# Cross-attention and mixture kernel: the folded matrix made and read by halves of its channel groups

## The chip, the cores and the metric

The kernel runs on one core of one Trainium2 chip. The metric is the device time of one execution in microseconds (us). Before the change it is 1835.5 us, the median of three runs (1834.83 to 1835.59).

## The reference

Two layers with a residual each, over 32 batches of 128 rows and 1024 columns (for the attention, 128 channels and 1024 positions). All in float32.

```python
# attention, per batch: x_ = layernorm(x), 8 heads of 64
q = softmax(Wq @ x_, over a head's 64 channels) * 64**-0.5
k, v = split(Wkv @ context);  k = softmax(k, over the 1024 positions)
ctx = einsum('bhdn,bhen->bhde', k, v)
out = einsum('bhde,bhdn->bhen', ctx, q)
out = Wout @ out + b_out
x = x + (out - mean) * rsqrt(var + 1e-05) * g      # over the 128 channels
# feed-forward, xf = layernorm(x) by row: 64 experts of rank 16, the best 16
scores = xf @ Wr.T;  gates = softmax(top_k(scores, 16))
h = einsum('nd,krd->nkr', xf, A)
x = x + einsum('nkr,kdr->nd', h * G[:, :, None], B) * 2.0
```

## The kernel before

The program has two stages. Stage one computes the attention for all 32 batches and writes it to a DRAM tensor; stage two adds it, normalises, and runs the experts, one batch after the other. This case is about stage one, which ends some 1060 us into the span.

Every float32 product is made of three: each operand is split in a high part (the value rounded to the fp32r type) and a low part (value minus high part), and `split_products` (lines 50 to 54) multiplies high by high, high by low and low by high into one PSUM sum. The high part is a copy on ScalarE, the low part a subtraction on VectorE or GpSimd.

Stage one is a software pipeline over steps `s`. In step `s`, TensorE makes keys (`K0` to `K3`) and queries (`Q0` to `Q3`) of batch `s`, transposes keys (`KT`) and queries (`QT`) of batch `s - 1` and adds up its weighted sums and its output; the last quarter of the output (`add_output(s - 2, 3)`) falls into the next step. It never makes `v`: the kernel first sums keys times context (`add_weighted`, four calls, into `acc[:, 0]`), which gives a 128x512 matrix `t`. It then multiplies `t` with the folded weights `z` (value and output projections in one), in `fold`: for each of the four channel groups `j` (two heads of 64 each) three products of 256 columns. The result in PSUM, `folded`, has for each group the two heads side by side. `folded_hi(b, h)` on ScalarE copies head `h` (64 partitions) of all four groups to `m_hi`, `folded_lo(b, h)` on VectorE subtracts it to give `m_lo`; the shape of each is 64x512. `add_output(b, j)` multiplies group `j` of `m_hi` and `m_lo` with the transposed queries `q_hi`, `q_lo` (`qh`, `ql` in the trace) and sums over the four groups in `acc`.

PSUM has four pairs of banks. Pair 3 is `acc`; the others are shared out by a fixed ring of jobs (`RING`, `PAIR`), and each job waits until the one before it in its pair is read (`wait_slot`, with `slot_read`). The fold is job `M0`, in pair 2; after it in that pair comes `QT2`.

Each engine runs its own list of work in order, written out in its `step` function; semaphores link them. Around the change:

- TensorE: `keys 2`, `fold`, `turn_query 1`, `queries 3`, `add_output 0`, `turn_query 2`, `keys 3`, `add_output 1`, `turn_query 3`, `add_output 2`, then in the next step `queries 0`, `turn_keys 0` and `1`, `add_output 3`, `keys 0`, `turn_keys 2`, `queries 1`, `add_weighted 0` and `1`, `turn_keys 3`, `keys 1`, `queries 2`, `turn_query 0`, `add_weighted 2` and `3`.
- ScalarE: `weighted_hi` (`t_hi`), `context_turned_hi`, `exp_keys 2` (`ek`, line 671), `folded_hi` twice (line 704), `query_hi 1` (`qh`, line 660), `norm_x` (`xn`, line 718), `x_hi` (`xn_hi`, line 724), `query_hi 2`, and on.
- VectorE: `weighted_lo` (`t_lo`), `min_keys 2` (`k_min`, line 946), `sum_queries 1`, `invert_sums 0` and `1` (`q_inv`, line 942), `folded_lo` twice (line 976), `query_lo 1` (`ql`, line 917), `max_queries 3` and on, without a gap in its list up to `min_keys 0` of the next step.
- GpSimd: `norm_queries 0` and `1` (`eq`, line 536), `x_lo` (`xn_lo`, line 530), `context_turned_lo` (`cT_lo`), `context_lo` (`ctx_lo`), `norm_queries 2`, and in the next step `keys_lo 0` and `1` (`kT_lo`, line 540), `norm_queries 3`, `keys_lo 2` and `3`.

`keys_lo` reads `kT_hi`, which ScalarE copies from the transposed keys; `add_weighted(b, i)` waits for `kT_lo` of its `i`. The first output product waits thus:

```python
pe.wait_ge(q_lo_ready, 4 * b + j + 1)
if j == 0:
    pe.wait_ge(m_lo_ready, 2 * b + 2)
    pe.wait_ge(t_lo_ready, b + 1)
```

Of the kernel before, what the change touches and what calls it, by code (L numbers as in the profile page):

```python
# [16 lines left out]
F32 = mybir.dt.float32  # L17
F32R = mybir.dt.float32r
ALU = mybir.AluOpType
# [6 lines left out]
HEADS, DH = 8, 64  # L26
# [11 lines left out]
def wait_for(eng, sem, value):  # L38

    if isinstance(value, int) and value <= 0:  # L40
        return
    eng.wait_ge(sem, value)
# [7 lines left out]
def split_products(pe, out, stat_hi, stat_lo, mov_hi, mov_lo, first, last):  # L50

    pe.matmul(out, stat_hi, mov_hi, start=first, stop=False)  # L52
    pe.matmul(out, stat_hi, mov_lo, start=False, stop=False)  # L53
    return pe.matmul(out, stat_lo, mov_hi, start=False, stop=last)  # L54
# [20 lines left out]
PER_BATCH = {"K": 4, "Q": 4, "KT": 4, "M": 1, "QT": 4}  # L75
# [15 lines left out]
def xattn_ffn(nc, x, context, Wq, Wkv, Wout, b_out, g, A, B, Wr, out):  # L91
# [4 lines left out]
    with ExitStack() as ctx:  # L96
        def at(name, unit, shape, dt=F32):

            return nc.alloc_sbuf_tensor_at(name, shape, dt, offset=MAP_FROM + int(unit * UNIT))
# [13 lines left out]
        def sem(name):  # L113
            return ctx.enter_context(nc.semaphore(name))
# [33 lines left out]
        m_hi, m_lo = at("m_hi", 50, [P, CH, P], F32R), at("m_lo", 50.5, [P, CH, P], F32R)  # L148
# [17 lines left out]
              for i, part in enumerate(("hi", "lo"))]  # L166
# [37 lines left out]
        t_part, m_made, o_part = sem("t_part"), sem("m_made"), sem("o_part")  # L204
# [4 lines left out]
        t_lo_ready, k_inv_ready, m_lo_ready = sem("t_lo_ready"), sem("k_inv_ready"), sem("m_lo_ready")  # L209
# [4 lines left out]
        cT_hi_ready, t_hi_ready, m_hi_ready, o_copied = (  # L214
            sem("cT_hi_ready"), sem("t_hi_ready"), sem("m_hi_ready"), sem("o_copied"))
# [9 lines left out]
        slot_read = {"K": k_exp, "Q": q_shifted, "KT": kT_copied, "M": m_lo_ready,  # L225
                     "QT": q_lo_ready}
# [4 lines left out]
        def flat(job):  # L231
            return slot(job).rearrange("p a b -> p (a b)")
# [4 lines left out]
        folded = flat("M0").rearrange("p (j h c) -> p j h c", j=CH, h=2)  # L237

        def on(kind, s, edge):

            return not edge or 0 <= s - DELAY[kind] < BATCHES

        def wait_slot(eng, job, s, edge):

            n, back = RING.index(job), 0
            while True:
                n -= 1
                if n < 0:
                    n, back = n + len(RING), back + 1
                if PAIR[RING[n]] != PAIR[job]:  # L250
                    continue
                kind, i = RING[n][:-1], int(RING[n][-1])
                if edge and s - back < 0:
                    return
                if edge and s - back == BATCHES and RING[n] in PLACES:
                    eng.wait_ge(w_lo_ready, PLACES.index(RING[n]) + 1)
                    return
                if on(kind, s - back, edge):
                    b = s - back - DELAY[kind]

                    wait_for(eng, slot_read[kind], 2 * b + 2 if kind == "M" else PER_BATCH[kind] * b + i + 1)
                    return

        def each_step(eng, step):
# [379 lines left out]
        def _(act):  # L644
# [49 lines left out]

            def weighted_hi(b):
                act.wait_ge(t_part, 4 * b + 4)
                wait_for(act, m_made, b)
                act.copy(t_hi[:, :], acc[:, 0]).then_inc(t_hi_ready, 1)

            def folded_hi(b, h):  # L700
                r = slice(h * DH, (h + 1) * DH)
                act.wait_ge(m_made, b + 1)
                wait_for(act, o_part, 4 * b)
                act.copy(m_hi[r, :, :], folded[r, :, h, :]).then_inc(m_hi_ready, 1)  # L704

            def negate_mean(b):
                act.wait_ge(x_mean_ready, b + 1)
# [93 lines left out]
            def last_step(s, par):  # L801
# [16 lines left out]
                norm_rows(0, 0)  # L818
                weight_hi(4)
                weighted_hi(LAST)  # L820
                weight_hi(5)
                folded_hi(LAST, 0)
                folded_hi(LAST, 1)
                act.wait_ge(b_placed, 16 * EXPERTS)
                load_raw(act, A_JOBS + 1)
# [8 lines left out]
            def step(s, par, edge):  # L834
# [35 lines left out]
                if KT:  # L870
                    weighted_hi(s - 1)
# [6 lines left out]
                if M:  # L878
                    folded_hi(s - 1, 0)
                    folded_hi(s - 1, 1)  # L880
# [20 lines left out]
        def _(dve):  # L901
# [68 lines left out]
                dve.wait_ge(t_hi_ready, b + 1)  # L970
                dve.tensor_tensor(t_lo[:, :], acc[:, 0], t_hi[:, :].bitcast(F32), ALU.subtract).then_inc(t_lo_ready, 1)

            def folded_lo(b, h):
                r = slice(h * DH, (h + 1) * DH)
                dve.wait_ge(m_hi_ready, 2 * b + h + 1)
                dve.tensor_tensor(m_lo[r, :, :], folded[r, :, h, :], m_hi[r, :, :].bitcast(F32),  # L976
                                  ALU.subtract).then_inc(m_lo_ready, 1)

            def turn_context(b, p):
                dve.wait_ge(blk_loaded[p], 16 * 8 * (b - p) + 256)  # L980
# [221 lines left out]
            def step(s, par, edge):  # L1202
# [61 lines left out]
                if M:  # L1264
                    folded_lo(s - 1, 0)
                    folded_lo(s - 1, 1)
# [19 lines left out]
        def _(pe):  # L1286
# [27 lines left out]
            def keys(s, par, i, edge):  # L1314

                wait_slot(pe, f"K{i}", s, edge)
                if i == 0:
                    pe.wait_ge(ctx_lo_ready, s + 1)
                    if edge and s == 0:
                        pe.wait_ge(qk_lo_ready, 2)  # L1320
                out = slot(f"K{i}")
                for n in range(2):
                    c = slice(n * BANK, (n + 1) * BANK)
                    last = split_products(pe, out[:, n], wk_hi[:, i * P:(i + 1) * P], wk_lo[:, i * P:(i + 1) * P],
                                          ctx_hi[par][:, c], ctx_lo[par][:, c], True, True)
                last.then_inc(k_made, 1)

            def queries(s, par, i, edge):

                wait_slot(pe, f"Q{i}", s, edge)  # L1330
                if i == 0:
                    pe.wait_ge(xn_lo_ready, s + 1)
                out = slot(f"Q{i}")
                for n in range(2):
                    c = slice((2 * i + n) * P, (2 * i + n + 1) * P)
                    last = split_products(pe, out[:, n], xn_hi[par][:, c], xn_lo[par][:, c],
                                          wq_hi[:, :], wq_lo[:, :], True, True)
                last.then_inc(q_made, 1)

            def turn_query(s, par, j, edge):  # L1340
                wait_slot(pe, f"QT{j}", s, edge)
                pe.wait_ge(q_normed, 4 * (s - 1) + 4)
                out = flat(f"QT{j}")
                for n in range(NCH):
                    last = pe.transpose(out[:, n * P:(n + 1) * P], eq[1 - par][:, n, j * P:(j + 1) * P], ident[:, :])  # L1345
                last.then_inc(q_turned, 1)
# [11 lines left out]
            def add_output(b, j):  # L1358

                pe.wait_ge(q_lo_ready, 4 * b + j + 1)  # L1360
                if j == 0:
                    if isinstance(b, int) and b >= LAST - 1:
                        pe.wait_ge(var_ready, b - LAST + 2)
                    pe.wait_ge(m_lo_ready, 2 * b + 2)
                    pe.wait_ge(t_lo_ready, b + 1)
                for n in range(2):
                    c = slice(n * BANK, (n + 1) * BANK)
                    last = split_products(pe, acc[:, n], m_hi[:, j, :], m_lo[:, j, :], q_hi[:, j % 2, c],
                                          q_lo[:, j % 2, c], j == 0, j == CH - 1)
                last.then_inc(o_part, 1)  # L1370
# [15 lines left out]
            def fold(s, edge):  # L1386

                wait_slot(pe, "M0", s, edge)
                pe.wait_ge(t_lo_ready, s - 1 + 1)
                for j in range(CH):  # L1390
                    out = flat("M0")[:, 2 * j * P:2 * (j + 1) * P]
                    c, z = slice(j * P, (j + 1) * P), slice(2 * j * P, 2 * (j + 1) * P)
                    last = split_products(pe, out, t_hi[:, c], t_lo[:, c], z_hi[:, z], z_lo[:, z], True, True)
                last.then_inc(m_made, 1)

            def weight_rows(n):
                pe.wait_ge(raw_loaded[RAW_SLOT[n]], raw_count(n))
# [127 lines left out]
            def step(s, par, edge):  # L1525
# [40 lines left out]
                if M:  # L1566
                    fold(s, edge)
# [39 lines left out]
```

## Time and profile before

| what | value |
|---|---|
| median of 3 runs | 1835.5 us (1834.83 to 1835.59) |
| profiled execution, its own time | 1831.64 us |
| span of the profiled execution | 1830.0 us |
| TensorE busy, share of the span | 1775.2 us, 97% |
| VectorE busy | 1480.1 us, 81% |
| ScalarE busy | 1040.4 us, 57% |
| GpSimd busy | 1208.9 us, 66% |
| granted TensorE clock, mean | 0.993 |

In the profile, PE is TensorE's matmuls, PEld its weight loads, DVE VectorE, ACT ScalarE, POOL GpSimd, SP the engine that issues most DMAs. A line such as L704 is a line of the kernel before. In the lists of instructions, the bracket behind a row is the time that its engine was idle before it, and what released it. The end of a matmul is modelled: where matmuls follow without a pause, the distance of their starts (0.23 us for 512 columns) is the time that each takes, not the duration in the row.

### The profile page before, as it was taken

The numbers are of one execution on the slowest core, as the hardware profiler recorded it, in microseconds if no ns is written. First come the engines' busy times: TensorE is split into PE (matmuls) and PEld (weight loads), VectorE is DVE, ScalarE is ACT, GpSimd is POOL, SyncE is SP. The second block draws the span as 40 slices with busy tenths as digits, with TensorE's granted clock in tenths as the row PEclk, the third lists the DMA queues.
The fourth block names the chain that finished last, engine by engine and source line by source line (L and its number), as shares of the span: only waits on it lengthen the run. The fifth ranks groups of instructions, "written<-read, shape, count | busy, mean of one in ns | idle before, by whom it ended". The sixth has DMA issues, their size and how long they took to land.

```text
span 1830.0 us, 29075 instructions
## 1 busy us (share of the span) xinstructions
PE 1775.2 (97%) x9578; PEld 1531.7 (84%) x9578; DVE 1480.1 (81%) x1979; ACT 1040.4 (57%) x1270; POOL 1208.9 (66%) x582
## 2 busy tenths in 40 slices
PE   5999999999999999999999889999999999999998
PEld 4888888888888888888888778998899999999997
DVE  6999999999999999999999967777777777777751
ACT  4888888888888888888888742222222222222210
POOL 3878787878878787878878735554555555555531
PEclk8999999999999999999999989999999999999999
DMA  6242333333342333334243364444444444444431
GB/s 155 65 107 73 94 86 82 88 89 91 75 106 72 92 88 81 88 88 93 75 94 110 128 186 139 156 163 154 160 160 160 159 160 158 156 159 158 157 135 55
DMA packets 295197, 214.83 MB, mean 117 GB/s; under 512 B 215088, under 2 KB 257072, under 8 KB 295152
## 3 DMA queue, kind: packets, MB, share of 16 engines
q1 hardware_dynamic: 281504, 190.65, 35.3%
q0 software_dynamic: 4608, 16.78, 3.1%
q10 hardware_dynamic: 9040, 6.82, 1.3%
q8 instruction: 26, 0.43, 0.1%
q14 instruction: 19, 0.16, 0.0%
HBM read 147.59 MB, written 70.78 MB: 119 GB/s over the span
## 4 chain that ended last, share of the span: by engine, by line
PE 84%; DVE 6%; issue 5%; POOL 2%; ACT 2%; DMA 1%; DVEq 0%; SPq 0%; ACTq 0%; POOLq 0%
PE ps L52 25%; PE ps L54 24%; PE ps L53 24%; PE ps L1355 6%; PE ps L1345 5%; DVE k_min L946 2%; DVE m_lo L976 1%; ACT m_hi L704 1%; POOL rstd_c L551 1%; ACT ek L671 0%; POOL hT_lo L566 0%; DVE w_ra_lo L986 0%; DMA work<-x_turn 0%; POOL o_blk L557 0%; PE ps L1401 0%
## 5 line engine op out<-in xcount | busy, mean ns | idle before, releaser
L536 POOL TENSOR_TENSOR eq<-eq,q_inv 128x1024 f32<-128x1024 f32 x128 | 242.4, 1900 | 162.1 <-DVE q_inv L942 162.1
L540 POOL TENSOR_TENSOR kT_lo<-kT,kT_hi 128x1024 fp32r<-128x1024 f32 x128 | 305.8, 2399 | 34.9 <-ACT kT_hi L653 31.6
L561 POOL TENSOR_TENSOR xT_lo<-work,xT_hi 128x1024 fp32r<-128x1024 f32 x32 | 76.4, 2389 | 307.8 <-ACT xT_hi L756 307.8
L52 PE MATMUL ps<-w_ra_hi,xT_hi 128*128 128x384 f32 (+1 forms) x768 | 251.2, 327 | 1.6 <-POOL xT_lo L561 1.6
L53 PE MATMUL ps<-w_ra_lo,xT_hi 128*128 128x384 f32 (+1 forms) x768 | 250.7, 326 | 0.0
L54 PE MATMUL ps<-w_ra_hi,xT_lo 128*128 128x384 f32 (+1 forms) x768 | 250.6, 326 | 0.0
L52 PE MATMUL ps<-w_b_hi,hT_hi 128*128 128x512 f32 x496 | 196.0, 395 | 0.0
L54 PE MATMUL ps<-w_b_hi,hT_lo 128*128 128x512 f32 x496 | 194.1, 391 | 0.0
L53 PE MATMUL ps<-w_b_lo,hT_hi 128*128 128x512 f32 x496 | 193.6, 390 | 0.0
L660 ACT ACTIVATE qh<-ps,k_inv 128x1024 fp32r<-128x1024 f32 x128 | 142.9, 1117 | 71.3 <-PE ps L1345 65.7
L551 POOL TENSOR_TENSOR rstd_c<-var_c,minus_half 128x32 f32<-128x32 f32 x32 | 173.4, 5420 | 10.0 <-DVE var_c L1012 10.0
L946 DVE TENSOR_REDUCE k_min<-ps 128x1 f32<-128x1024 f32 x128 | 155.7, 1217 | 28.3 <-PE ps L54 26.6
L917 DVE SCALAR_TENSOR_TENSOR ql<-ps,k_inv,qh 128x1024 fp32r<-128x1024 f32 x128 | 160.9, 1257 | 11.9 <-ACT qh L660 11.9
L925 DVE TENSOR_REDUCE q_max<-ps 128x16 f32<-128x1024 f32 x128 | 155.5, 1215 | 12.4 <-PE ps L54 8.1
L671 ACT ACTIVATE ek<-ps,k_min 128x1024 f32<-128x1024 f32 x128 | 142.1, 1110 | 39.0 <-DVE k_min L946 38.9
L931 DVE TENSOR_TENSOR eq<-ps,q_max 128x1024 f32<-128x1024 f32 x128 | 155.5, 1215 | 3.3
L937 DVE TENSOR_REDUCE q_sum<-eq 128x16 f32<-128x1024 f32 x128 | 153.2, 1197 | 0.0
L745 ACT ACTIVATE ps<-o_blk 128x1024 f32<-128x1024 f32 x29 | 29.8, 1029 | 211.2 <-DVE o_blk L1002 211.2
L648 ACT COPY kT<-ps 128x1024 f32<-128x1024 f32 x128 | 129.7, 1013 | 35.4 <-PE ps L1355 35.4
L52 PEld LDWEIGHTS ps<-w_ra_hi,xT_hi 128*128 128x128 f32 x768 | 144.8, 188 | 3.8 <-issue 2.6
L53 PEld LDWEIGHTS ps<-w_ra_lo,xT_hi 128*128 128x128 f32 x768 | 144.6, 188 | 1.0
L54 PEld LDWEIGHTS ps<-w_ra_hi,xT_lo 128*128 128x128 f32 x768 | 144.6, 188 | 0.0
(152 smaller groups left out, 4727.1 us busy)
## 6 DMA issues: line engine op xcount, KB each, us to landing
x_sb<-in_x SPq DMA_DIRECT2D x64, 512.0 KB, 4.3
ctx_sb<-in_ctx SPq DMA_DIRECT2D x32, 512.0 KB, 3.6
ctx_hi<-in_ctx POOLq DMA_DIRECT2D x32, 512.0 KB, 3.9
ctx_blk<-in_ctx SPq DMA_DIRECT2D x512, 32.0 KB, 2.2
attention_out<-o_sb SPq DMA_DIRECT2D x32, 512.0 KB, 2.7
o_sb<-attention_out SPq DMA_DIRECT2D x32, 512.0 KB, 4.4
x_turn<-x_blk SPq DMA_DIRECT2D x32, 512.0 KB, 2.6
work<-x_turn SPq DMA_DIRECT2D x128, 128.0 KB, 2.8
```

Of the source, the lines that this page charges most:

```text
L52: pe.matmul(out, stat_hi, mov_hi, start=first, stop=False)
L53: pe.matmul(out, stat_hi, mov_lo, start=False, stop=False)
L54: return pe.matmul(out, stat_lo, mov_hi, start=False, stop=last)
L536: pool.tensor_tensor(v, v, per_row(q_inv[:, i, :], 2 * HEADS, DH), ALU.mult).then_inc(q_normed, 1)
L540: pool.tensor_tensor(kT_lo[:, i % 2, :, :], kT[:, i % 2, :, :], kT_hi[:, i % 2, :, :].bitcast(F32), ALU.subtract).then_inc(kT_lo_ready, 1)
L551: pool.tensor_tensor(rstd_c[:, :], var_c[:, :], w["minus_half"][:, 0:1].broadcast_to([P, NBLK]), ALU.pow).then_inc(rstd_c_ready, 1)
L660: act.activation(q_hi[:, j % 2, :], flat(f"QT{j}"), ACT.Copy, bias=0.0, scale=k_inv[:, p, j:j + 1]).then_inc(q_hi_ready, 1)
L917: dve.scalar_tensor_tensor(out=q_lo[:, j % 2, :], in0=flat(f"QT{j}"), scalar=k_inv[:, p, j:j + 1], in1=q_hi[:, j % 2, :].bitcast(F32), op0 ...
L925: dve.tensor_reduce(q_max[:, i, :], src, X, ALU.max).then_inc(q_max_ready, 1)
L931: dve.tensor_tensor(dst, src, per_row(q_max[:, i, :], 2 * HEADS, DH), ALU.subtract).then_inc(q_shifted, 1)
L937: dve.tensor_reduce(q_sum[:, i, :], v, X, ALU.add).then_inc(q_summed, 1)
L946: dve.tensor_reduce(k_min[:, p, i:i + 1], flat(f"K{i}"), X, ALU.min).then_inc(k_min_ready, 1)
```

## The change

The folded matrix is made and read by halves: channel groups 0 and 1 are the first half, 2 and 3 the second.

- `fold` raises `m_made` twice per batch, after group 1 and after group 3, instead of once.
- `folded_hi(b, half)` waits for its half of the fold and copies it in two pieces of 64x256, one per head; both calls together are four pieces, where there were two of 64x512.
- `folded_lo(b, half)` subtracts in the same four pieces, each waiting for its `m_hi`.
- `add_output` waits at `j == 0` for the first two `m_lo` pieces of the batch only, and at `j == 2` for all four.
- The counts that others wait for are adapted (`weighted_hi`, and the slot of `M0` in `wait_slot`, which is read when all four `m_lo` are made).

```diff
@@ wait_slot
-                    wait_for(eng, slot_read[kind], 2 * b + 2 if kind == "M" else PER_BATCH[kind] * b + i + 1)
+                    wait_for(eng, slot_read[kind], 4 * b + 4 if kind == "M" else PER_BATCH[kind] * b + i + 1)
@@ scalar
             def weighted_hi(b):
                 act.wait_ge(t_part, 4 * b + 4)
-                wait_for(act, m_made, b)
+                wait_for(act, m_made, 2 * b)
                 act.copy(t_hi[:, :], acc[:, 0]).then_inc(t_hi_ready, 1)
 
-            def folded_hi(b, h):
-                r = slice(h * DH, (h + 1) * DH)
-                act.wait_ge(m_made, b + 1)
+            def folded_hi(b, half):
+                jj = slice(2 * half, 2 * half + 2)
+                act.wait_ge(m_made, 2 * b + half + 1)
                 wait_for(act, o_part, 4 * b)
-                act.copy(m_hi[r, :, :], folded[r, :, h, :]).then_inc(m_hi_ready, 1)
+                for h in range(2):
+                    r = slice(h * DH, (h + 1) * DH)
+                    act.copy(m_hi[r, jj, :], folded[r, jj, h, :]).then_inc(m_hi_ready, 1)
@@ vector
-            def folded_lo(b, h):
-                r = slice(h * DH, (h + 1) * DH)
-                dve.wait_ge(m_hi_ready, 2 * b + h + 1)
-                dve.tensor_tensor(m_lo[r, :, :], folded[r, :, h, :], m_hi[r, :, :].bitcast(F32),
-                                  ALU.subtract).then_inc(m_lo_ready, 1)
+            def folded_lo(b, half):
+                jj = slice(2 * half, 2 * half + 2)
+                for h in range(2):
+                    r = slice(h * DH, (h + 1) * DH)
+                    dve.wait_ge(m_hi_ready, 4 * b + 2 * half + h + 1)
+                    dve.tensor_tensor(m_lo[r, jj, :], folded[r, jj, h, :], m_hi[r, jj, :].bitcast(F32),
+                                      ALU.subtract).then_inc(m_lo_ready, 1)
@@ tensor
-                    pe.wait_ge(m_lo_ready, 2 * b + 2)
+                    pe.wait_ge(m_lo_ready, 4 * b + 2)
                     pe.wait_ge(t_lo_ready, b + 1)
+                if j == 2:
+                    pe.wait_ge(m_lo_ready, 4 * b + 4)
...
-                last.then_inc(m_made, 1)
+                    if j % 2:
+                        last.then_inc(m_made, 1)
```

ScalarE in step 2, from `t_hi` to `xn_hi`, in the kernel before:

```order
L698 CAST t_hi<-ps 128x512 [waits m_made,t_part]
L729 CAST cT_hi<-cT 128x1024 [waits t_part,c_turned]
L671 ACTIVATE ek_83,k_sum<-ps,k_min 128x1024 [waits k_min_ready]
L704 CAST m_hi<-ps 64x512 [waits o_part,m_made] x2
L660 ACTIVATE qh<-ps,k_inv 128x1024 [waits o_part,q_turned]
L718 ACTIVATE xn<-x_sb,shift,rstd 128x1024 [waits xn_lo_ready,shift_ready]
L724 CAST xn_hi_74<-xn 128x1024 [waits q_made,xn_ready]
```

and in the changed one:

```order
L698 CAST t_hi<-ps 128x512 [waits m_made,t_part]
L731 CAST cT_hi<-cT 128x1024 [waits t_part,c_turned]
L671 ACTIVATE ek_83,k_sum<-ps,k_min 128x1024 [waits k_min_ready]
L706 CAST m_hi<-ps 64x256 [waits o_part,m_made]
L706 CAST m_hi<-ps 64x256
L706 CAST m_hi<-ps 64x256 [waits o_part,m_made]
L706 CAST m_hi<-ps 64x256
L660 ACTIVATE qh<-ps,k_inv 128x1024 [waits o_part,q_turned]
L720 ACTIVATE xn<-x_sb,shift,rstd 128x1024 [waits xn_lo_ready,shift_ready]
L726 CAST xn_hi_74<-xn 128x1024 [waits q_made,xn_ready]
```

Four `m_hi` pieces stand where two stood, at the same place; nothing has changed its order. VectorE, the same step, before:

```order
L946 TENSOR_REDUCE k_min<-ps 128x1 [waits k_made]
L937 TENSOR_REDUCE q_sum<-eq_81 128x16 [waits q_exp]
L942 RECIPROCAL q_inv<-q_sum 128x16 [waits q_normed,q_summed] x2
L976 TENSOR_TENSOR m_lo<-ps,m_hi 64x512 [waits m_hi_ready] x2
L917 SCALAR_TENSOR_TENSOR ql<-ps,k_inv,qh 128x1024 [waits q_hi_ready]
```

and in the changed one:

```order
L948 TENSOR_REDUCE k_min<-ps 128x1 [waits k_made]
L939 TENSOR_REDUCE q_sum<-eq_81 128x16 [waits q_exp]
L944 RECIPROCAL q_inv<-q_sum 128x16 [waits q_normed,q_summed] x2
L980 TENSOR_TENSOR m_lo<-ps,m_hi 64x256 [waits m_hi_ready] x4
L919 SCALAR_TENSOR_TENSOR ql<-ps,k_inv,qh 128x1024 [waits q_hi_ready]
```

Here too four pieces stand for two, each with its own wait. TensorE's instructions keep their order and number; only its waits differ.

## Rows read from the trace of the kernel before

**Rows 1.** The page, part 1: busy time, share of the span, instructions of each engine

```profile
PE 1775.2 (97%) x9578; PEld 1531.7 (84%) x9578; DVE 1480.1 (81%) x1979; ACT 1040.4 (57%) x1270; POOL 1208.9 (66%) x582
```

**Rows 2.** List of waits, whole span: us in total, times, longest us

```profile
PE ps L52 <- DVE m_lo L976: 7.0, 27, 0.5
```

**Rows 3.** Timeline of TensorE: start, duration in us, instruction, idle before

```profile
67.60 0.47 PE L52 MATMUL ps<-qh,m_hi 128*128 128x512 f32 x1 [0.30 <-issue]
...
636.26 0.39 PE L53 MATMUL ps<-wq_lo,xn_hi 128*128 128x512 f32 x1
636.49 0.40 PE L54 MATMUL ps<-wq_hi,xn_lo 128*128 128x512 f32 x1
637.14 0.50 PE L52 MATMUL ps<-qh,m_hi 128*128 128x512 f32 x1 [0.25 <-DVE m_lo L976]
637.48 0.40 PE L53 MATMUL ps<-ql,m_hi 128*128 128x512 f32 x1
...
639.42 0.48 PE L52 MATMUL ps<-ctx_hi,wk_hi 128*128 128x512 f32 x1
...
1018.85 0.47 PE L52 MATMUL ps<-qh,m_hi 128*128 128x512 f32 x1 [0.45 <-DVE m_lo L976]
```

**Rows 4.** Timeline of the same step, three engines, from `K2` to `xn_hi`

```profile
632.29 0.39 PE L54 MATMUL ps<-ctx_hi,wk_lo 128*128 128x512 f32 x1
632.72 1.23 DVE L946 TENSOR_REDUCE k_min<-ps 128x1 f32<-128x1024 f32 x1
633.98 1.12 ACT L671 ACTIVATE ek<-ps,k_min 128x1024 f32<-128x1024 f32 x1 [1.09 <-DVE k_min L946]
634.20 0.28 PE L54 MATMUL ps<-z_hi,t_lo 128*128 128x256 f32 x1
635.08 1.17 ACT L704 CAST m_hi<-ps 64x512 fp32r<-64x512 f32 x2
635.68 1.41 DVE L976 TENSOR_TENSOR m_lo<-ps,m_hi 64x512 fp32r<-64x512 f32 x2 [0.24 <-ACT m_hi L704]
636.28 1.11 ACT L660 ACTIVATE qh<-ps,k_inv 128x1024 fp32r<-128x1024 f32 x1
637.29 1.24 ACT L718 ACTIVATE xn<-x_sb,shift,rstd 128x1024 f32<-128x1024 f32 x1
637.43 1.28 DVE L917 SCALAR_TENSOR_TENSOR ql<-ps,k_inv,qh 128x1024 fp32r<-128x1024 f32 x1 [0.34 <-ACT qh L660]
638.56 1.05 ACT L724 CAST xn_hi<-xn 128x1024 fp32r<-128x1024 f32 x1
```

**Rows 5.** Groups by form, whole span: busy us, mean ns, idle before

```profile
L648 ACT COPY kT<-ps 128x1024 f32<-128x1024 f32 x128 | 129.7, 1013 | 35.4 <-PE ps L1355 35.4
L692 ACT COPY ek<-ps 64x512 f32<-64x512 f32 x2 | 1.1, 572 | 0.0
L693 ACT COPY bias<-ps 128x1 f32<-128x1 f32 x1 | 0.2, 159 | 0.0
L775 ACT ACTIVATE e_rest<-rest,neg_top 128x64 f32<-128x64 f32 x32 | 11.2, 349 | 15.9 <-DVE rest L1054 15.9
L1026 DVE TENSOR_TENSOR hg<-ps,gate 128x256 f32<-128x256 f32 x32 | 13.6, 425 | 2.9
```

**Rows 6.** Timeline of ScalarE in step 0, the projection's two copies

```profile
29.74 1.17 ACT L692 COPY ek<-ps 64x512 f32<-64x512 f32 x2
```

**Rows 7.** Timeline of VectorE, the first minimum of the step after

```profile
650.59 1.23 DVE L946 TENSOR_REDUCE k_min<-ps 128x1 f32<-128x1024 f32 x1 [0.83 <-PE ps L54]
```

**Rows 8.** Timeline of GpSimd behind `xn_hi`

```profile
639.76 2.42 POOL L530 TENSOR_TENSOR xn_lo<-xn,xn_hi 128x1024 fp32r<-128x1024 f32 x1 [0.68 <-ACT xn_hi L724]
642.12 2.40 POOL L523 TENSOR_TENSOR cT_lo<-cT,cT_hi 128x1024 fp32r<-128x1024 f32 x1
...
649.20 4.75 POOL L540 TENSOR_TENSOR kT_lo<-kT,kT_hi 128x1024 fp32r<-128x1024 f32 x2 [0.46 <-ACT kT_hi L653]
```

**Rows 9.** Timeline of TensorE, the first product that reads the second `kT_lo`

```profile
654.02 0.48 PE L52 MATMUL ps<-kT_hi,cT_hi 128*128 128x512 f32 x1
```

## The prediction

> **What bounds the kernel now.** I read the page's engine totals first. TensorE is busy for 97% of the span, and the four others are well below it [rows 1], so only time in which TensorE stands still can be won. Then the list of waits: among the waits of TensorE that repeat in stage one, the largest by far is on `m_lo`, the low half of the folded matrix, 27 recorded times for 7.0 us [rows 2]. The reader should see that it is one short wait in every step, not one long one.
>
> The timeline of one step shows its true size. Two back-to-back 512-column products start 0.23 us apart (636.26, 636.49). The first output product starts 0.65 us after the one ahead of it (637.14), and the next only 0.34 us after that [rows 3]. So the stall is 0.42 us plus a slower restart of 0.11: 0.53 us. The first such row is at 67.60 (step 1), the last at 1018.85 (step 31), so there are 30 loops of (1018.85 - 67.60) / 30 = 31.7 us between them.
>
> Now the chain that ends in this stall [rows 4]: TensorE's last product of `K2` (632.29 + 0.39), VectorE's minimum `k_min` (632.72), ScalarE's exponential `ek` (633.98), its two `m_hi` pieces (635.08, 1.17 together), VectorE's two `m_lo` pieces (635.68 to 637.09), TensorE at 637.14. The last fold product ended at 634.20 + 0.28 = 634.48, 0.60 us ahead of `m_hi`: ScalarE comes to `m_hi` late because of `ek`, not because of the fold.
>
> **The fold counted by halves.** No instruction is added; ScalarE would find its first half of `m_made` some 0.7 us earlier, but it is busy with `ek` until 635.08. Worth nothing. What covers it is `ek`; only in the last, drained step (no `ek` there) could it bring some tenths, once.
>
> **`m_hi` in four pieces of 64x256 instead of two of 64x512.** This is the price that decides, and no ScalarE instruction of this form is in the trace. A COPY from PSUM takes 1013 ns for 1024 columns and 572 for 512 [rows 5], thus 0.86 ns a column, so 256 columns take about 572 - 220 = 352 ns. Start to start, the two old pieces took 636.28 - 635.08 = 1.20 us, 0.60 each [rows 4], so I take 0.38 us for a new one, 4 x 0.38 = 1.52, **0.32 us more on ScalarE per step**. Bounds: half of 0.60, that is 0.30 each, if nothing of the price is fixed (0 more); and 349 ns for a 128x64 exponential plus 192 columns x 0.86 = 0.51 us each (0.86 more), which has another function and a bias operand [rows 5]. I stay near the COPY rows, which have the operation's own source and kind.
>
> Two copies of the projection have no wait between them, and still took 1.17 us for two [rows 6]: pieces on alternating partition halves do not overlap, though the 1024-column ones do by 0.10 (636.28 + 1.11 against 637.29) [rows 4].
>
> **`m_lo` in four pieces.** A VectorE product with a 128x256 PSUM input takes 425 ns [rows 5]; with 0.03 between pieces, 4 x 0.455 = 1.82 against 1.41 for the two old ones. The first half: `m_hi` pieces end near 635.44 and 635.82; VectorE is idle for 0.24 before 635.68 [rows 4], so free at 635.44; so its first two pieces end near 636.34. TensorE could go on at 636.49 + 0.23 = 636.72. **The first output product then waits for nothing, with about 0.3 us to spare: 0.53 us per step off TensorE's own line.** The second half is done near 637.3; the transposes that overwrite the slot come behind six products of 0.23, at 636.72 + 1.4 = 638.1 at the earliest, and the third output group after `K3` (639.42). VectorE goes on with `ql` once `qh` is there, 0.32 us later than now (637.43 becomes 637.75, end near 639.03); the products of `K3` that need it, now at 639.42 [rows 3], would want to start at 638.89 and wait a little, until 639.08. VectorE and what follows then run 0.3 us later against a TensorE 0.34 earlier; VectorE had 0.83 us idle before the next step's first minimum (650.59) [rows 7], which covers that.
>
> **What is late next.** Behind `m_hi`, ScalarE has `qh`, `xn` and `xn_hi`, without a gap (636.28, 637.29, 638.56) [rows 4]. `xn_hi` releases GpSimd, which runs `xn_lo`, `cT_lo`, `ctx_lo`, one `eq` and then `kT_lo` [rows 8]. All but the last are back to back from 639.76, and each starts 0.05 before the one ahead has ended (642.12 against 639.76 + 2.42); only before `kT_lo` is there 0.46 us idle, plus that 0.05: 0.51. It waits there for `kT_hi`, that is for TensorE. `kT_lo` ends at 649.20 + 4.75 = 653.95, and TensorE starts the product that reads it at 654.02 [rows 9]: no spare time. So there is a loop K2, `k_min`, `ek`, `m_hi`, `qh`, `xn`, `xn_hi`, GpSimd, `kT_lo`, weighted sums, next K2, whose spare time in 31.7 us is that 0.46 to 0.51. Lengthening `m_hi` by 0.32 uses two thirds of it. **TensorE wins 0.53 us at one place and gives most of it back before the second weighted sum**, where a wait on `kT_lo` appears.
>
> Sum: 0.49 - 0.32 = 0.17, less 0.03 for the longer latency and restart when TensorE really stands still there: 0.14 us per step. Over 30 loops: 4.2 us. In step 31 there are no next inputs, so GpSimd's line is empty and TensorE keeps most of its 0.53: 0.4 more. **Total 4.6 us less.** Everything behind stage one follows it unchanged. The profiled execution, 1831.64 us, would be 1827.0; it lies 3.9 us below the median of the runs, and I take the difference over: 1835.5 - 4.6 = **1830.9 us**.
>
> The extra wait ahead of the third output group costs nothing: its pieces are done 2 us before `K3` already. SP's and GpSimd's own instructions are unchanged, and so are the DMAs.
>
> **Rivals.** A change within 0.2%, 3.7 us, is about what a measurement of this kernel can't tell from none.
>
> *Cheap pieces.* If pieces overlap by 0.10 as the 1024-column ones do, an added one costs 0.16 - 0.10 = 0.06: 0.12 more per step, 0.49 - 0.12 = 0.37 won, 30 x 0.37 + 0.4 = 11.5 us: 1824.0. Against it stand the two copies at 29.74 [rows 6]. The Trainium skill (Perfetto Trace Analysis, Optimizing Scalar/DVE Operations) gives an access overhead of about 51 ns for each ScalarE instruction on PSUM; by that the two added ones would cost 0.10 and the time would be some 1823.4. The trace speaks for about 130 ns by the COPY rows instead (572 - 512 x 0.86).
>
> *Everything handed back.* With 0.41 to 0.44 us a piece the GpSimd loop takes all: the wait on `m_lo` goes, one of the same size on `kT_lo` comes. At 0.41 the sum is 30 x (0.46 - 0.44) + 0.4 = 1.0 less, at 0.44 it is 2.6 more: 1834.5 to 1838.1, the middle 1836.3. For it: 0.03 us more per piece is all it takes; the 64x512 pieces themselves took 0.60 start to start where the COPY row says 0.572.
>
> *Slower through GpSimd.* The same loop, but it decides the whole from 0.425 us a piece on, where 4 x 0.425 - 1.20 = 0.50 is its spare time. At 0.45 it is 0.60 more against 0.49: 0.11, with the 0.03 of the restart 0.14 per step, 4.2 us, less the 0.4: 1839.3. For it speaks the 349 ns of a 128x64 exponential; against it that a copy has no bias and that 159 ns is the row of a 128x1 copy [rows 5], from which a straight line to 572 gives 0.366 for 256 columns.
>
> **How the numbers follow.** Forecast (pieces of 0.35 to 0.41 us, 1 to 8 us won) 0.67; cheap pieces 0.13; all handed back 0.12; slower 0.08. Within the forecast a gain above 3.7 us needs 30 x (0.46 - added) + 0.4 > 3.7, so less than 0.35 us added, under 0.3875 us a piece; I give that 0.40 of the 0.67, the value taken being 0.38. Faster: 0.40 + 0.13 = 0.53. Same: 0.27 + 0.12 = 0.39. Slower: 0.08. The range reaches down to the cheap-piece time, 1824.0, and up to 1837.0, what pieces of 0.43 us give; what is beyond either end is the slower case, a little of the handed-back one and half of the cheap pieces, about 0.16.
>
> **What would show it.** In the profile after: no wait of TensorE on `m_lo`; a repeated wait on `kT_lo` of 0.2 to 0.4 us, once per step; `m_hi` four pieces, about 1.5 us together; GpSimd's idle time before the first `kT_lo` gone, its `xn_lo` 0.3 us later after K2 than now; a step 0.14 us shorter. A step 0.4 us shorter with GpSimd still idle before `kT_lo` would make the prediction wrong on the fast side; pieces of 0.45 us and a longer step on the slow one. If the wait on `m_lo` stayed, VectorE's pieces would be what I misjudged.

## The result and the profile after

The changed kernel takes 1828.76 us (median of 6 runs, 1825.26 to 1830.36) against 1834.74 for the kernel before (median of 6). The ratio is 0.997, 95% interval 0.9959 to 0.9981: 5.5 us less, between 3.5 and 7.5. The forecast was 4.6 less, through a loop over GpSimd that would take back most of what TensorE won; the forecast time was 1830.9 us, from 1835.5 for the kernel before.

Part 1 of the page of the changed kernel:

```profile
PE 1775.3 (97%) x9578; PEld 1533.5 (84%) x9578; DVE 1489.3 (81%) x2043; ACT 1047.5 (57%) x1334; POOL 1208.4 (66%) x582
```

TensorE's work is that of [rows 1]; VectorE and ScalarE have 64 instructions more each. Its span is 1827.5 us against 1830.0. That is a poor measure here: the part behind the last output product, which the change doesn't touch, took between 766.7 and 771.6 us in the twelve traces, a spread about as large as the gain. Stage one can be read by itself. From the first output product of step 1 to that of step 31 it was 1018.85 - 67.60 = 951.25 us [rows 3]; these are the same two in the changed kernel, 946.26 us apart, 5.0 less:

```profile
67.97 0.39 PE L52 MATMUL ps<-qh,m_hi 128*128 128x512 f32 x1
...
1014.23 0.40 PE L52 MATMUL ps<-qh,m_hi 128*128 128x512 f32 x1
```

The timeline of TensorE in one step, as [rows 3] has it for the kernel before; the difference of starts is what to read:

```profile
634.27 0.39 PE L53 MATMUL ps<-wq_lo,xn_hi 128*128 128x512 f32 x1
634.49 0.39 PE L54 MATMUL ps<-wq_hi,xn_lo 128*128 128x512 f32 x1
634.72 0.40 PE L52 MATMUL ps<-qh,m_hi 128*128 128x512 f32 x1
634.96 0.39 PE L53 MATMUL ps<-ql,m_hi 128*128 128x512 f32 x1
...
636.11 1.03 PE L1349 MATMUL ps<-ident,eq 128*128 128x128 f32 x8
637.13 0.50 PE L52 MATMUL ps<-ctx_hi,wk_hi 128*128 128x512 f32 x1
...
651.52 0.39 PE L54 MATMUL ps<-kT_hi,cT_lo 128*128 128x512 f32 x1
651.84 0.50 PE L52 MATMUL ps<-kT_hi,cT_hi 128*128 128x512 f32 x1
652.17 0.39 PE L53 MATMUL ps<-kT_lo,cT_hi 128*128 128x512 f32 x1
```

The first output product (634.72) now starts 0.23 us after the product ahead of it and the next 0.24 after it: the stall of 0.42 and the slow restart are gone. In their place stand smaller ones. The first product of `K3` starts 1.02 us after the transposes (636.11, 637.13) where it was 0.79 (638.63 and 639.42 before), and the second weighted sum starts 0.32 after the product ahead of it (651.52, 651.84) where it was 0.22 (653.80 to the 654.02 of [rows 9]). Neither has an idle time of the multiplier in brackets; they show in the weight loads. The lists of waits (total, times, longest, in us) name them, two rows of the kernel before and then three of the changed one:

```profile
PEld ps L52 <- POOL kT_lo L540: 9.8, 34, 0.7
PEld ps L52 <- DVE ql L917: 1.7, 1, 1.7
...
PEld ps L52 <- POOL kT_lo L540: 13.3, 34, 0.7
PEld ps L52 <- DVE ql L919: 8.8, 32, 1.7
PE ps L52 <- DVE t_lo L973: 5.5, 26, 0.2
```

The row on `kT_lo` was there before; it has grown. The row on `t_lo` is new: averaged over 26 steps, the first product of the fold starts 0.60 us after the product ahead of it, where it was 0.52. The first product of `Q3`, some 2 us later, comes 0.08 us sooner than it did, so the two cancel.

There is no row of TensorE's output products waiting for `m_lo` any more. The one wait for it that is left is in the last, drained step, where `turn_query 2` overwrites the fold's slot and must wait for all of `m_lo`. The row of the kernel before comes first:

```profile
1052.51 1.09 PE L1345 MATMUL ps<-ident,eq 128*128 128x128 f32 x8 [0.22 <-DVE m_lo L976]
...
1048.49 1.09 PE L1349 MATMUL ps<-ident,eq 128*128 128x128 f32 x8 [0.59 <-DVE m_lo L980]
```

From the start of the fold's last product (1049.97 and 1045.59) that is 2.54 us before and 2.90 after: here the change loses 0.36 us. The last of the high output products starts at 1062.50 before and at 1058.47 after, so from the first one to it stage one takes 994.90 and 990.50 us: 4.4 us gained in all.

The other engines from `ek` on, as in [rows 4]:

```profile
631.98 1.12 ACT L671 ACTIVATE ek<-ps,k_min 128x1024 f32<-128x1024 f32 x1 [1.01 <-DVE k_min L948]
633.08 1.53 ACT L706 CAST m_hi<-ps 64x256 fp32r<-64x256 f32 x4
633.47 1.78 DVE L980 TENSOR_TENSOR m_lo<-ps,m_hi 64x256 fp32r<-64x256 f32 x4
634.64 1.12 ACT L660 ACTIVATE qh<-ps,k_inv 128x1024 fp32r<-128x1024 f32 x1
635.79 1.28 DVE L919 SCALAR_TENSOR_TENSOR ql<-ps,k_inv,qh 128x1024 fp32r<-128x1024 f32 x1 [0.54 <-ACT qh L660]
636.91 1.05 ACT L726 CAST xn_hi<-xn 128x1024 fp32r<-128x1024 f32 x1
```

and their groups by form (busy us, mean ns, idle before):

```profile
L980 DVE TENSOR_TENSOR m_lo<-ps,m_hi 64x256 fp32r<-64x256 f32 x128 | 54.0, 422 | 4.2
L706 ACT CAST m_hi<-ps 64x256 fp32r<-64x256 f32 x128 | 46.6, 364 | 2.4
```

From the first `m_hi` piece to `qh` it is 634.64 - 633.08 = 1.56 us, 0.39 a piece, 0.36 more than the 1.20 of [rows 4]. And GpSimd, as in [rows 8]:

```profile
638.10 2.41 POOL L530 TENSOR_TENSOR xn_lo<-xn,xn_hi 128x1024 fp32r<-128x1024 f32 x1 [1.02 <-ACT xn_hi L726]
640.46 2.40 POOL L523 TENSOR_TENSOR cT_lo<-cT,cT_hi 128x1024 fp32r<-128x1024 f32 x1
642.81 2.39 POOL L518 TENSOR_TENSOR ctx_lo<-ctx_sb,ctx_hi 128x1024 fp32r<-128x1024 f32 x1
645.16 1.91 POOL L536 TENSOR_TENSOR eq<-eq,q_inv 128x1024 f32<-128x1024 f32 x1
647.03 4.75 POOL L540 TENSOR_TENSOR kT_lo<-kT,kT_hi 128x1024 fp32r<-128x1024 f32 x2
```

It waits 0.34 us longer for `xn_hi` (1.02 against 0.68), and the 0.46 us of idle time before `kT_lo` is gone: five instructions back to back, and the product that reads the last of them starts at 651.84, 0.06 after it has ended (647.03 + 4.75 = 651.78).

### The profile page after: what moved, and what is told of

Same layout as the page of the kernel before. It is cut to its first block, busy times and chain, and to the rows that moved or that the text cites. A ratio compares the mean times of both kernels' runs of the same rounds, so it can differ in the third digit from the quotient of the medians.

```text
span 1827.5 us, 29209 instructions
## 1 busy us (share of the span) xinstructions
PE 1775.3 (97%) x9578; PEld 1533.5 (84%) x9578; DVE 1489.3 (81%) x2043; ACT 1047.5 (57%) x1334; POOL 1208.4 (66%) x582
## 4 chain that ended last, share of the span: by engine, by line
PE 82%; issue 6%; POOL 5%; DVE 4%; ACT 2%; DMA 1%; DVEq 0%; ACTq 0%; SPq 0%; POOLq 0%
PE ps L52 24%; PE ps L54 23%; PE ps L53 23%; PE ps L1349 6%; PE ps L1359 6%; POOL rstd_c L551 1%; DVE t_lo L973 1%; ACT t_hi L698 1%; POOL hT_lo L566 1%; POOL o_blk L557 1%; DMA out_sb<-b_turned 0%; DVE w_ra_lo L990 0%; PE ps L1408 0%; DMA ek<-in_L_xattn_Wkv 0%; POOL xT_lo L561 0%
```

## The experiments

Ten kernels were run. Since the effects are below 1% of the time, each has two measures: the ratio to the kernel before, and the length of a step in its trace. The latter is the distance between the starts of the first `kT_lo` on GpSimd in two steps 28 apart, divided by 28:

| kernel | two starts, us | step, us | ratio to before (95%) |
|---|---|---|---|
| before | 111.16, 997.38 | 31.650 | 1 |
| the change | 111.78, 993.51 | 31.490 | 0.997 (0.9959 to 0.9981) |
| e1, only `m_lo` in halves | 110.21, 985.91 | 31.275 | 0.9939 (0.9924 to 0.9953) |
| e2, four pieces, wait for all | 111.28, 1002.04 | 31.813 | 1.0026 (1.0015 to 1.0037) |
| e3, fold counted whole | 111.49, 993.07 | 31.485 | 0.9968 (0.9959 to 0.9978) |
| e4, e1 + `xn_hi` in 4 | 109.80, 987.17 | 31.335 | 0.9945 (0.9928 to 0.9962) |
| e5, `m_lo` in three | 110.70, 989.21 | 31.375 | 0.9949 (0.9929 to 0.997) |
| e6, e1 + `xn_hi` in 8 | 112.58, 1000.37 | 31.707 | 1.0012 (1.0002 to 1.0021) |
| e7, before + `xn_hi` in 8 | 112.47, 1000.60 | 31.719 | 1.0012 (1.0002 to 1.0021) |
| e8, change + `xn_hi` in 4 | 112.54, 1000.15 | 31.700 | 0.9999 (0.9989 to 1.001) |

### e2 and e3: the parts of the change

e2 keeps the pieces of the change and takes away their use:

```diff
 # from the change
                 if j == 0:
-                    pe.wait_ge(m_lo_ready, 4 * b + 2)
+                    pe.wait_ge(m_lo_ready, 4 * b + 4)
                     pe.wait_ge(t_lo_ready, b + 1)
-                if j == 2:
-                    pe.wait_ge(m_lo_ready, 4 * b + 4)
```

> The change with its price but without its use: m_hi and m_lo in four pieces, the first output product waits for all of them. Loop theory: m_lo ends 0.15 to 0.2 us later than before, the stall of TensorE in front of the first output product grows from 0.42 to about 0.6, step about 31.85 us, 4 to 6 us slower than before. Rival (four pieces pipeline so well that the split itself is free, and wins): no slower than before.

It is slower by 0.26%, 4.8 us, and the step by 0.163 us. Its timeline of TensorE in front of the first output product:

```profile
639.26 0.40 PE L54 MATMUL ps<-wq_hi,xn_lo 128*128 128x512 f32 x1
640.11 0.47 PE L52 MATMUL ps<-qh,m_hi 128*128 128x512 f32 x1 [0.46 <-issue]
```

0.85 us instead of the 0.65 of [rows 3]. So the smaller pieces by themselves cost 0.16 us a step, and the gain comes from the product's shorter wait. e3 takes back the counting of the fold:

```diff
 # from the change
-                wait_for(act, m_made, 2 * b)
+                wait_for(act, m_made, b)
...
-                act.wait_ge(m_made, 2 * b + half + 1)
+                act.wait_ge(m_made, b + 1)
...
-                    if j % 2:
-                        last.then_inc(m_made, 1)
+                last.then_inc(m_made, 1)
```

> The change, but the fold is counted once, after its last group, as before. Loop theory: m_hi starts when ek has ended, 0.6 us after the fold, so the step stays at 31.49 us and the time that of the change within 1 us; only in the last step m_hi may come some tenths later. Rival (counting the fold by halves brings part of the gain): step longer than 31.55 us and less than 5 us won on before.

The step is 31.485 against 31.490 and the ratios agree. The counting by halves is worth nothing, as ScalarE comes to `m_hi` only after `ek`. All it does is to move 0.08 us from `Q3` to the fold: in e3 both distances are those of the kernel before. In the drained step, too, it brings nothing: from the fold's last group to the last output product it is 13.1 us in both.

### e1 and e5: another place to cut

e1 leaves ScalarE alone and cuts VectorE's part only:

```diff
 # from before
-            def folded_lo(b, h):
-                r = slice(h * DH, (h + 1) * DH)
-                dve.wait_ge(m_hi_ready, 2 * b + h + 1)
-                dve.tensor_tensor(m_lo[r, :, :], folded[r, :, h, :], m_hi[r, :, :].bitcast(F32),
-                                  ALU.subtract).then_inc(m_lo_ready, 1)
+            def folded_lo(b, half):
+                jj = slice(2 * half, 2 * half + 2)
+                for h in range(2):
+                    r = slice(h * DH, (h + 1) * DH)
+                    if half == 0:
+                        dve.wait_ge(m_hi_ready, 2 * b + h + 1)
+                    dve.tensor_tensor(m_lo[r, jj, :], folded[r, jj, h, :], m_hi[r, jj, :].bitcast(F32),
+                                      ALU.subtract).then_inc(m_lo_ready, 1)
```

with the waits of `add_output` and of the slot as in the change.

> Only the low halves are split: m_hi stays in two pieces of 64x512, m_lo is made in four of 64x256 in the order first half, second half, and the first output product waits for the first half. Loop theory (GpSimd's list behind m_hi is the next bound): m_hi is no longer than before, so the spare 0.46 to 0.51 us of that list can all be used. The second m_hi piece ends at 636.25 on the scale of the trace of before, the first-half m_lo near 636.7, TensorE is ready at 636.72: step 31.68 - 0.45 = about 31.2 us, 13 to 15 us less than before, GpSimd idle before the first kT_lo 0.0 to 0.1. Rival (the gain of the change comes from m_hi being there earlier): less than the change wins, step above 31.5 us.

It takes 1821.39 us (median of 5 runs), ratio 0.9939, 11 us less than before and about twice the change's gain. The expectation was 13 to 15 us and a step shorter by 0.45 us; it fell by 0.375. Its timelines of ScalarE and VectorE, and of TensorE at the first output product:

```profile
628.15 1.17 ACT L704 CAST m_hi<-ps 64x512 fp32r<-64x512 f32 x2
629.35 1.12 ACT L660 ACTIVATE qh<-ps,k_inv 128x1024 fp32r<-128x1024 f32 x1
...
628.75 0.42 DVE L979 TENSOR_TENSOR m_lo<-ps,m_hi 64x256 fp32r<-64x256 f32 x1 [0.24 <-ACT m_hi L704]
629.36 1.33 DVE L979 TENSOR_TENSOR m_lo<-ps,m_hi 64x256 fp32r<-64x256 f32 x3 [0.19 <-ACT m_hi L704]
...
629.57 0.39 PE L54 MATMUL ps<-wq_hi,xn_lo 128*128 128x512 f32 x1
629.89 0.47 PE L52 MATMUL ps<-qh,m_hi 128*128 128x512 f32 x1
630.19 0.40 PE L53 MATMUL ps<-ql,m_hi 128*128 128x512 f32 x1
```

The second `m_lo` piece (629.36 + 0.42 = 629.78) comes just too late: the product starts 0.32 us after the one ahead of it instead of 0.23, and the next 0.30 after that. That leaves 0.16 of the 0.53 us of the stall, and 0.53 - 0.16 = 0.37 is what the step fell by. So the first-half `m_lo` was the bound here, not GpSimd's list, which the expectation took; GpSimd still has 0.13 us of idle time before `kT_lo`. `qh` stands 1.20 us after `m_hi` as before, so neither `ql` nor GpSimd has moved.

e5 cuts only the second head's piece, so that VectorE has three:

```diff
 # from before
                 dve.wait_ge(m_hi_ready, 2 * b + h + 1)
-                dve.tensor_tensor(m_lo[r, :, :], folded[r, :, h, :], m_hi[r, :, :].bitcast(F32),
-                                  ALU.subtract).then_inc(m_lo_ready, 1)
+                for jj in (slice(0, CH),) if h == 0 else (slice(0, 2), slice(2, CH)):
+                    dve.tensor_tensor(m_lo[r, jj, :], folded[r, jj, h, :], m_hi[r, jj, :].bitcast(F32),
+                                      ALU.subtract).then_inc(m_lo_ready, 1)
```

> m_hi in two pieces, m_lo in three: head 0 whole, then head 1 by halves; the first output product waits for the second piece. Loop theory: GpSimd's list is as free as in the kernel with four m_lo pieces, but what the first product needs ends 0.05 to 0.1 us later (688 + 422 ns behind the first m_hi instead of the second m_hi plus 422): step 31.3 to 31.4 us, 9 to 12 us less than before, 1 to 3 more than with four pieces. Rival (VectorE's total decides, it has one piece less): step not longer than 31.27 us.

The step is 0.10 us longer than e1's, as expected, with a piece less on VectorE. The time of the piece that the product waits for counts, not VectorE's total. By time alone e5 and e1 can't be told apart: their intervals overlap.

### e4, e6, e7 and e8: the loop over GpSimd

The prediction rests on a loop in which `xn_hi`, GpSimd's list and `kT_lo` stand. The rival is the other wait that came up, of `K3` on `ql`. The two part behind `qh`: `xn_hi` is on the first path only. So `xn_hi` was made slower, by cutting it:

```diff
 # n = 4 or 8
-                act.copy(xn_hi[p][:, :], xn[:, :]).then_inc(xn_hi_ready, 1)
+                for k in range(n):
+                    c = slice(k * (N // n), (k + 1) * (N // n))
+                    act.copy(xn_hi[p][:, c], xn[:, c]).then_inc(xn_hi_ready, 1)
```

with `x_lo` waiting for all pieces. It lengthens ScalarE's own list behind `xn_hi` as well; which wait takes up the delay has to be read from TensorE's line. The same edit was made in e1 (e4 with four pieces, e6 with eight), in the kernel before (e7, eight) and in the changed one (e8, four).

> The first kernel of this set (only the low halves split) with the copy xn_hi, which stands behind qh on ScalarE, cut in four pieces of 128x256: 0.3 to 0.5 us more on ScalarE between qh and GpSimd's xn_lo, nothing more ahead of qh and ql. Loop theory: that much of the gain is taken back one for one, through a wait of TensorE on kT_lo: step 31.5 to 31.75 us. Rival (in the changed kernel the wait of the K3 products on ql is what bounds, and GpSimd only happens to be busy): xn_hi is on no path to ql, so the step stays near 31.2 us.

> Only m_lo split, and xn_hi in eight pieces of 128x128. Four pieces moved the start of xn_lo by 0.21 us; eight should move it by 0.45 to 0.55. Loop theory: of that, 0.18 is spare in the kernel with only m_lo split, the rest lengthens the step: 31.27 + 0.3 to 0.4 = 31.55 to 31.65 us, about 10 us more than without, with a wait of TensorE on kT_lo. Rival (the bound is the wait on ql, ahead of xn_hi): step 31.27 us, the same time.

> The kernel before, with xn_hi in eight pieces. Loop theory: 0.45 to 0.55 us more ahead of GpSimd meets 0.46 to 0.51 us of spare time: the idle time before the first kT_lo goes, and the step stays within 0.07 of 31.68 us; at most 2 us slower. Rival (whatever lengthens ScalarE by this much costs as much): step 32.1 to 32.2 us, 14 us slower.

> The changed kernel, with xn_hi in four pieces, 0.21 us more ahead of GpSimd and nothing ahead of ql. Loop theory: the changed kernel's GpSimd list has no spare time, so the step grows by all of it, 31.49 to 31.70 us, and the gain over before is gone. Rival (the products of K3 waiting for ql are its bound): step 31.49 us, the time of the change.

e4 missed its expectation and settled nothing by itself. Four pieces of 128x256 took 1.33 us for 1.05, and `xn_lo` came only 0.21 us later (0.88 idle in front of it instead of 0.67), about what e1 had to spare. The step grew by 0.06. e7 and e8 came out as expected. e6 was 31.71 where 31.55 to 31.65 was expected, and about 13 us slower than e1 instead of 10, since eight pieces delayed `xn_lo` by 0.59 us and not by 0.45 to 0.55; against the delay that it really had, it fits. The timeline of GpSimd in the three kernels, e6:

```profile
642.67 2.39 POOL L530 TENSOR_TENSOR xn_lo<-xn,xn_hi 128x1024 fp32r<-128x1024 f32 x1 [1.26 <-ACT xn_hi L726]
...
649.73 1.91 POOL L536 TENSOR_TENSOR eq<-eq,q_inv 128x1024 f32<-128x1024 f32 x1
651.59 4.76 POOL L540 TENSOR_TENSOR kT_lo<-kT,kT_hi 128x1024 fp32r<-128x1024 f32 x2
```

e7:

```profile
642.75 2.41 POOL L530 TENSOR_TENSOR xn_lo<-xn,xn_hi 128x1024 fp32r<-128x1024 f32 x1 [1.25 <-ACT xn_hi L726]
...
649.81 1.93 POOL L536 TENSOR_TENSOR eq<-eq,q_inv 128x1024 f32<-128x1024 f32 x1
651.67 4.79 POOL L540 TENSOR_TENSOR kT_lo<-kT,kT_hi 128x1024 fp32r<-128x1024 f32 x2
```

e8:

```profile
642.50 2.41 POOL L530 TENSOR_TENSOR xn_lo<-xn,xn_hi 128x1024 fp32r<-128x1024 f32 x1 [1.23 <-ACT xn_hi L728]
...
649.56 1.94 POOL L536 TENSOR_TENSOR eq<-eq,q_inv 128x1024 f32<-128x1024 f32 x1
651.42 4.78 POOL L540 TENSOR_TENSOR kT_lo<-kT,kT_hi 128x1024 fp32r<-128x1024 f32 x2
```

In all three GpSimd is back to back from `xn_lo` to `kT_lo`. The bracket in front of `xn_lo` is the delay; its growth and what was spare give the step (us):

| kernel | `xn_lo` later by | spare time taken up first | expected growth | measured |
|---|---|---|---|---|
| e4 against e1 | 0.88 - 0.67 = 0.21 | 0.18 | 0.03 | 0.06 |
| e7 against before | 1.25 - 0.68 = 0.57 | 0.46 + 0.05 = 0.51 [rows 8] | 0.06 | 0.07 |
| e6 against e1 | 1.26 - 0.67 = 0.59 | 0.18 | 0.41 | 0.43 |
| e8 against the change | 1.23 - 1.02 = 0.21 | 0 | 0.21 | 0.21 |

The 0.18 us of e1 comes from its own trace: `kT_lo` started 0.13 after the `eq` ahead of it had ended, plus the 0.05 by which these instructions overlap. In e8 the wait of `K3` on `ql` was as long as in the change (1.01 us after the transposes), and the second weighted sum started 0.50 after the product ahead of it instead of 0.32. Averaged over 26 steps it is 0.53 against 0.32, so this one wait, for `kT_lo`, grew by the 0.21 by which the step did, and no other of TensorE's distances changed by more than 0.015:

```profile
655.76 0.39 PE L54 MATMUL ps<-kT_hi,cT_lo 128*128 128x512 f32 x1
656.26 0.50 PE L52 MATMUL ps<-kT_hi,cT_hi 128*128 128x512 f32 x1
```

e8 takes as long as the kernel before (ratio 0.9999); e7 is some 2 us slower than it, the 0.07 us of 30 loops. So the same kind of edit cost next to nothing before, and all of its size after: the changed kernel is bound by the loop over GpSimd.

### e9 and e10: GpSimd set free

Both kernels leave out half of the columns of `cT_lo` in steps 4 to 29, only to see what GpSimd's time is worth.

```diff
 # GpSimd's cT_lo, in the rolled loop only
+                c = slice(0, N if isinstance(b, int) else N // 2)
-                pool.tensor_tensor(cT_lo[:, :, :].rearrange("p a b -> p (a b)"), cT[:, :],
-                                   cT_hi[:, :, :].rearrange("p a b -> p (a b)").bitcast(F32),
+                pool.tensor_tensor(cT_lo[:, :, :].rearrange("p a b -> p (a b)")[:, c], cT[:, c],
+                                   cT_hi[:, :, :].rearrange("p a b -> p (a b)")[:, c].bitcast(F32),
                                    ALU.subtract).then_inc(cT_lo_ready, 1)
```

> The changed kernel; in the rolled loop (steps 4 to 29) GpSimd subtracts only the first half of the columns of cT_lo, so the other half keeps older values and the output is not the reference's. GpSimd's list is then 1.2 us shorter and can bound nothing. Loop theory with a second loop behind it (ek, four m_hi pieces, qh, ql, the products of K3): the wait on kT_lo goes, the wait of K3 on ql stays, and the step falls only by what TensorE lost at the second weighted sum, 0.10 us, to 31.39 us. Rival (GpSimd is the only bound): TensorE keeps all 0.53, step near 31.15 us, the wait on ql shrinks too.

> The same shorter cT_lo in the kernel with only m_lo split. Theory: there GpSimd had 0.18 us of spare time and is no bound; the first output product still starts some 0.1 us late behind the second m_lo piece, and the step stays at 31.27 us. Rival (GpSimd bounds there too): step 31.1 to 31.2 us.

Here the steps outside the rolled loop keep the full list, so the step is read inside it. In e9, the first products of `K3`, one step apart:

```profile
636.45 0.50 PE L52 MATMUL ps<-ctx_hi,wk_hi 128*128 128x512 f32 x1
...
667.87 0.50 PE L52 MATMUL ps<-ctx_hi,wk_hi 128*128 128x512 f32 x1
```

One turn is 31.42 us. Over 23 turns, between the first `kT_lo` at 206.65 and at 929.00, the mean is 31.41, 0.08 less than the change's 31.49. GpSimd now has 0.99 us idle before `kT_lo`, and `K3` still starts 1.02 us after the transposes. Only the last of TensorE's losses went, as expected. A second bound lies 0.08 us below the first. By the waits of the trace it is `ek`, four `m_hi` pieces, `qh`, `ql`, `K3`; no run shortened that path alone. Both run over ScalarE's longer `m_hi`. The times agree (ratio 0.9953, 0.9937 to 0.997), but their interval reaches to the change's. In e10 the mean over the same turns (205.41 to 925.06) is 31.29, where e1 has 31.28: there GpSimd is no bound, and the 1.1 us taken from it bring nothing (ratio 0.9941, 0.9925 to 0.9958).

## Why the prediction was right

- **The stall and its size.** 0.53 us per step off TensorE's own line, with the first output product waiting for nothing: it is at 0.23 us distance now, and 0.24 to the next. Right.
- **The fold by halves is worth nothing.** Right (e3), in the drained step too, where some tenths were thought possible.
- **The price of an `m_hi` piece**, the term that I said decides: 0.38 us start to start was taken from the COPY rows, 0.39 was measured (mean 364 ns for an estimated 352), so 0.36 more per step instead of 0.32. The low bound of 0.30 a piece, and the rival of cheap pieces, fell: these pieces don't overlap. The Trainium skill (Perfetto Trace Analysis, Optimizing Scalar/DVE Operations) gives about 51 ns of access overhead for a ScalarE instruction on PSUM; two added pieces cost 360 ns here, 180 each. The measurement decides.
- **`m_lo` pieces.** 425 ns taken, 422 measured; the second half was in time in the loop. In the drained step it was not: see below.
- **What is late next.** The loop over GpSimd, right in its place and in its spare time of 0.46 to 0.51 us (e7: 0.57 us of delay cost 0.07). The change uses 0.34 to 0.35 of it, and what is left, 0.16, is the gain of a step.
- **The sum.** 0.14 us per step was forecast, 0.160 measured; over 30 loops 4.2 against 5.0 us in stage one. Two small terms were off and partly cancel: the pieces delayed `xn_lo` by 0.02 to 0.03 more than taken, and the 0.03 taken off for a real standstill of TensorE had no ground, since the slower restart at the second weighted sum was in the trace of before already (0.32 us to the next product there, 0.33 now). The rest is that I took 0.49, not 0.51, as spare.
- **The last steps.** The 0.4 us more of step 31 did not come. From the first output product of step 31 (5.0 us ahead) to the fold of the drained step the gain falls to 4.75, for `K3` of step 31 still waits for `ql`, 0.23 us longer than before. The drained step takes another 0.35: VectorE comes to `m_lo` no sooner, because it is busy with a weight's low part, its four pieces then take 0.37 us longer, and the transposes wait for all of them. I had counted the slot's wait as free from the loop alone. So stage one gained 4.4 us by the traces. That this is next to the forecast 4.6 is in part luck: 0.8 too little for the loops, 1.0 too much for the end.
- **Where the 0.53 went.** I expected a wait of 0.2 to 0.4 us on `kT_lo`, and by my own times (638.89 and 639.08) 0.19 at `K3`. The trace has 0.23 more at `K3` with 0.02 at its restart, and only 0.10 at the second weighted sum. In the loop that changes nothing in the sum, since what the loop over GpSimd gives back is fixed by its length and a wait ahead of it on TensorE only counts towards it. But I had not seen that the path over `ql` is only 0.08 us shorter (e9), so that freeing GpSimd alone would have brought little.
- **The rivals.** All handed back needed pieces of 0.41 us and more, 0.02 above the measured 0.39. e8 shows how near it was: with 0.21 us more ahead of GpSimd, the size of 0.05 a piece, the gain is zero.

What the prediction did not ask is whether `m_hi` had to be cut at all. The product's wait ends with `m_lo`, and VectorE's order alone brings the first half 0.37 us of the 0.53 sooner. e1 does this, with twice the gain, by leaving alone the engine whose list the next bound runs through.

## What to carry to other kernels

When a wait in front of the busiest engine is to be cut by making its input in pieces, follow each engine that must issue more pieces to what stands behind them: on ScalarE each added piece cost 0.18 us and went to the next bound, on VectorE four pieces for two cost 0.37 and met idle time. Here it paid to cut on the engine whose list had slack, and only the operation whose end was waited for. Look at the last step too: where the pieces are waited for all together, their price is not covered. The spare time of the next loop can be read before the change, as the idle time of its engines in front of what they hand over, and measured afterwards by slowing one operation that is on that loop and on no other.

## What the runs showed of the hardware

Copies on ScalarE cut by columns over all 128 partitions overlap, and the `m_hi` pieces, which alternate between partition halves, do not. In the kernel before, `cT_hi` starts 0.10 us before `t_hi`, a cast from PSUM over 128 partitions, has ended:

```profile
631.36 0.59 ACT L698 CAST t_hi<-ps 128x512 fp32r<-128x512 f32 x1 [0.37 <-PE ps L54]
631.84 1.05 ACT L729 CAST cT_hi<-cT 128x1024 fp32r<-128x1024 f32 x1
```

Eight pieces of 128x128 took 1.70 us in place of one of 1.05 (e7), thus 0.09 us for each added one:

```profile
640.98 1.70 ACT L726 CAST xn_hi<-xn 128x128 fp32r<-128x128 f32 x8
642.58 1.11 ACT L660 ACTIVATE qh<-ps,k_inv 128x1024 fp32r<-128x1024 f32 x1
```

Two added pieces of 64x256 cost 0.36, 0.18 each, and start 0.39 us apart at a duration of 0.364. `qh`, over all 128 partitions, doesn't overlap the `m_hi` piece ahead of it either (0.03 after its end). All of these instructions start at another partition than the one ahead of them; no run separates that from the 64 partitions of the pieces. Before the change I had seen it in a single pair of copies [rows 6] and in the two `m_hi` pieces.
